# A two-layer gated block: attention rebuilt with scores in row tiles, the mask as a matmul product, key sums on TensorE and the inverse by VectorE's reciprocal

## The chip, the cores and the metric

The kernel runs on one core of one Trainium2 chip. A core has five engines with queues of their own: TensorE (PE, with its weight loads as PEld), VectorE (DVE), ScalarE (ACT), GpSimd (POOL) and SyncE (SP), which issues DMAs here. They meet only in semaphores. The metric is device microseconds of one execution; less is better. The times are the median of several runs, and one execution was profiled.

## What is computed

The input is 32 sequences of 64 tokens with 128 features, a context of the same shape, and a mask over the keys of each sequence. The first layer is cross attention with 16 heads of 8 features, followed by a mixture of experts; the second layer is an mLSTM cell followed by a quantised feed-forward with a convolution. Each part adds its result to the running x, times the tanh of a gate. The change is in the first part alone, which reads:

```
q = layernorm(x) @ Wq + bq;   k = ctx @ Wk + bk;   v = ctx @ Wv + bv      # 16 heads of 8
p = softmax(where(mask, q @ k.T * 8 ** -0.5, -1e9))                       # 64 x 64 per head
x = x + tanh(g_xattn[0]) * ((p @ v) @ Wo + bo)
logits = layernorm(x) @ Wr                                                # for the experts
```

The layer norms have no scale, and all data are fp32.

## The kernel before

Three functions follow each other with a barrier between them: `attention`, `experts`, and `cell_and_feed_forward`. `attention` is hand-scheduled: for each engine one block lists its instructions in order, and every hand-off is a wait on a semaphore. The 2048 tokens are 16 tiles of 128 (`T`), taken in pairs: `U` = 8 units of 4 sequences (`UB`). Each engine's block runs a loop over `step`; in a step, one unit gets its scores, the one before it its weighted sum, the one before that its output projection and second layer norm, and the one before that its router logits.

In a step TensorE makes the scores of each of the four sequences by one matmul (`scores`, L548): the stationary operand holds the queries twice (`q2`, heads of one parity kept in each half, the rest zero), the moving one the keys eight times (`k8`), each copy zero outside one pair of heads, so one matmul over all 128 features gives 16 heads x 64 queries on 128 partitions x 8 groups of 64 keys. ScalarE makes these two queries and eight key copies out of PSUM (L416, L419). VectorE then scales the scores and takes the minimum with a mask tile (`score_max`, L676), takes the row maxima (L680), and after the exponential the row sums (L687) and their inverses (L690). GpSimd subtracts the maxima (`subtract_max`, L345) and multiplies with the inverses (`divide`, L350). TensorE transposes the probabilities (L566), ScalarE copies them to SBUF (L430), TensorE multiplies them with the values (`attend`, L580; the output lies on four column tiles of 32 partitions), ScalarE copies the result (`attended`, L425), and TensorE projects it (`project_out`, L588). VectorE adds bias and residual in two passes (`residual`, L695 and L699) and applies both layer norms (`apply0` L649, `apply1` L669), whose inverse deviations GpSimd computes as a power (`rstd0` L331, `rstd1` L339). At the end VectorE ranks the experts of the first ten tiles (`rank`, L111 to L115), four in step 8 and six in step 9; the other six are ranked in the next function.

Of the kernel before, what the change touches and what calls it, by code (L numbers as in the profile page):

```python
# [25 lines left out]
AX_X = mybir.AxisListType.X  # L26

# [176 lines left out]
def attention(nc, b):  # L204
# [5 lines left out]

    NJ = 2 * NG
    CLEAR = NS // 3
    QK = 2 + NJ

    with ExitStack() as ctx:
        def sb(name, shape, dt=F32):
# [3 lines left out]
        (s.wqkv_in, s.wo_in, s.cols_in, s.rows_in, s.gates_in, s.mask_in, s.wr_in, s.consts, s.picks, s.wo_perm,  # L220
         s.tg_done, s.wT_mm, s.wT_copy, s.ctxT_mm, s.ctxT_copy, s.bvb_done, s.bo_mm, s.bob_done, s.maskf, s.st0, s.mv0,
         s.ve0, s.rs0, s.xn0, s.xT_mm, s.xT_copy, s.q_mm, s.qk, s.sc_mm, s.smin, s.smax, s.ssub, s.sexp, s.ssum, s.rec,
         s.probs, s.v_mm, s.v_copy, s.pt_mm, s.pt_copy, s.pv_mm, s.at_copy, s.wo_mm, s.res_t, s.res_x, s.st1, s.mv1,
         s.ve1, s.rs1, s.xn1, s.x2_mm, s.x2_copy, s.lg_mm, s.lg_copy, s.earlier, s.rank) = semaphores(nc, b, "att", """
            wqkv_in wo_in cols_in rows_in gates_in mask_in wr_in consts picks wo_perm tg_done wT_mm wT_copy ctxT_mm
            ctxT_copy bvb_done bo_mm bob_done maskf st0 mv0 ve0 rs0 xn0 xT_mm xT_copy q_mm qk sc_mm smin smax ssub sexp
            ssum rec probs v_mm v_copy pt_mm pt_copy pv_mm at_copy wo_mm res_t res_x st1 mv1 ve1 rs1 xn1 x2_mm x2_copy
            lg_mm lg_copy earlier rank""")
        x_in = semaphores(nc, b, "att", "x_in0 x_in1 x_in2 x_in3")
        ctx_in = semaphores(nc, b, "att", "ctx_in0 ctx_in1 ctx_in2 ctx_in3")  # L230
        bank, X, ctx_tok, ctxT, ident, half_c, tg, xT2, lg = (
            b.bank, b.X, b.ctx_tok, b.ctxT, b.ident, b.half_c, b.tg, b.xT2, b.lg)
        w_nat = sb("w_nat", [P, 5, D])
        wT = sb("wT", [P, 5, D])
# [4 lines left out]
        half = sb("half", [P, 2])  # L239
        pair = sb("pair", [P, NJ])  # L240
        bias_q = sb("bias_q", [P, 2])
        bias_k = sb("bias_k", [P, NJ])
        mask_i = sb("mask_i", [P, NB, S], I32)
        maskf = sb("maskf", [P, NB, S])
# [10 lines left out]
        q2 = sb("q2", [P, 2, UB, 2 * S])  # L255
        k8 = sb("k8", [P, 2, NJ, UT])
        sc = sb("sc", [P, UB, NJ, S])
        smx = sb("smx", [P, UB, NJ])
        pr = sb("pr", [P, 2, UB, NJ, S])
        den = sb("den", [P, 2, UB * NJ])  # L260
        rec = sb("rec", [P, 2, UB * NJ])
        pt = sb("pt", [P, UB, NG * P])
        v32 = sb("v32", [P, 2, UB * NG, 2, 2, 2, DK])
        aT = sb("aT", [P, 2, UT])
        res = sb("res", [P, 2, D])
# [7 lines left out]
        def _(sp):  # L273
# [6 lines left out]

            tokens(0)
# [3 lines left out]
            for hh in range(2):  # L285
                sp.dma_start(mask_i[S * hh:S * hh + S, :, :], b.mask.rearrange("b q k -> q b k")).then_inc(s.mask_in, 16)
# [3 lines left out]
            tokens(1)  # L290
            sp.dma_start(wr_sb[:, :], b.wr).then_inc(s.wr_in, 16)
            tokens(2)
            tokens(3)
# [13 lines left out]
            sp.wait_ge(s.consts, 6)  # L307
# [7 lines left out]
        def _(pool):  # L315
# [5 lines left out]
            one(pool.memset(v32[:, :, :, :, :, :, :], 0.0))  # L321
            one(pool.memset(empty[:, :, :], 0.0))
            one(pool.memset(empty[:, :, TO:TO + 1], NOWHERE))
# [36 lines left out]
            for step in range(U + 2):  # L360
                for bi in range(UB):
                    if 1 <= step <= U:
                        divide(step - 1, bi)
                    if bi == 0 and step >= 1 and step + 2 < U:
                        rstd0(step + 2)
# [9 lines left out]
        def _(act):  # L375
# [70 lines left out]
            for step in range(U + 3):  # L446
# [12 lines left out]
                if now:  # L459
                    values(step)  # L460
# [1622 lines left out]
```

## Time and profile before

| | |
|---|---|
| median of three runs | 422.24 us (421.46 to 422.94) |
| profiled execution, its own time | 422.39 us |
| its span, first to last instruction | 420.7 us |
| TensorE busy | 328.5 us (78%) |
| VectorE busy | 296.5 us (70%) |
| ScalarE busy | 209.8 us (50%) |
| GpSimd busy | 239.0 us (57%) |
| mean granted TensorE clock | 0.896 |

The shares are means over three stages with different limits, so they say little about one of them. The first stage, `attention`, ends where GpSimd's first instruction of `experts` starts, at 138.26 us. In the views below L and a number is a line of the kernel; a buffer's name stands without its number; a time at the row's start is in us from the span's start, and the number after it is how long the instruction, or the merged run of "x" instructions, was busy. One fp32 matmul of the program stands as two instructions in the trace.

### The profile page before, as it was taken

Reading aid. Unit: us, or ns where it says so; the run is one execution under the profiler, and the core shown is the slowest. Engines: PE = TensorE matmul, PEld = TensorE weight load, DVE = VectorE, ACT = ScalarE, POOL = GpSimd, SP = SyncE. Lnnn points to the kernel's source line nnn. Section 1 sums busy time; section 2 is a strip of 40 time slices with the busy share of each in tenths; the row PEclk is TensorE's granted clock in tenths of the full one; section 3 lists DMA queues with packets and bytes.
Section 4 is the critical chain, followed back from the end, with each engine's and each line's share of the span. In section 5 each row is a group of like instructions: output and inputs, shape, how many; then the busy total and the mean of one; then the engine's idle time right before and its main releaser. Section 6 shows DMA issues by size and latency. Waiting matters only on the chain. (4 is left out here: it accounts for less than half of the span.)

```text
span 420.7 us, 7909 instructions
## 1 busy us (share of the span) xinstructions
PE 328.5 (78%) x2543; PEld 231.2 (55%) x2543; DVE 296.5 (70%) x839; ACT 209.8 (50%) x548; POOL 239.0 (57%) x261
## 2 busy tenths in 40 slices
PE   4668897878675499900999999963459999999995
PEld 3345565546453366900999999953336635454443
DVE  3597999998887898350488656624954988776853
ACT  2679878786652064000555555633116728465342
POOL 5256787776582647773075667750698891333300
PEclk9989989998997599955899999995558999999998
DMA  9999800000000001113710001007000000000001
GB/s 162 275 338 241 131 3 1 2 2 2 1 2 2 0 25 48 51 51 106 174 42 27 30 31 38 27 17 199 1 0 2 2 1 0 2 2 26 26 1 52
DMA packets 38435, 22.51 MB, mean 54 GB/s; under 512 B 8770, under 2 KB 36074, under 8 KB 38394
## 3 DMA queue, kind: packets, MB, share of 16 engines
q1 hardware_dynamic: 35690, 17.57, 18.1%
q0 software_dynamic: 2272, 4.24, 3.1%
q8 instruction: 21, 0.34, 0.4%
q10 hardware_dynamic: 432, 0.20, 0.2%
q14 instruction: 20, 0.16, 0.1%
HBM read 14.12 MB, written 8.33 MB: 53 GB/s over the span
## 5 line engine op out<-in xcount | busy, mean ns | idle before, releaser
L915 ACT ACTIVATE hs<-bank,w_now 128x128 f32<-128x128 f32 x156 | 44.6, 369 | 66.1 <-PE bank L986 66.1
L893 POOL DMA_INDIRECT tokens_y<-xs,to_i x39 | 49.0, 1255 | 39.3 <-DVE xs L1164 24.6
L345 POOL TENSOR_TENSOR pr<-sc,smx 128x512 f32<-128x512 f32 x32 | 33.4, 1044 | 29.5 <-DVE smx L680 29.5
L548 PE MATMUL bank<-k,q 128*128 128x512 f32 x64 | 37.5, 672 | 11.4 <-ACT k L419 9.6
L986 PE MATMUL bank<-xsT,w_now 128*128 128x128 f32 x312 | 45.3, 290 | 0.9 <-DVE xsT L1158 0.7
L1651 PE MATMUL bank<-f_w1T,f_xs 128*64 128x512 f32 x192 | 44.7, 600 | 0.6 <-ACT f_xs L1433 0.3
L1153 DVE TENSOR_SCALAR w_now<-w_all 128x1156 f32 x39 | 30.1, 771 | 18.0 <-DVE xs L1164 17.0
L986 PEld LDWEIGHTS bank<-xsT,w_now 128*128 128x128 f32 x312 | 39.5, 198 | 4.6 <-DVE xsT L1158 3.1
L886 POOL DMA_INDIRECT slots_x<-x2n,slot_i x32 | 33.5, 1048 | 14.6 <-issue 9.4
L996 PE MATMUL bank<-w_now,hs 128*128 128x128 f32 x312 | 41.3, 275 | 0.3 <-ACT hs L915 0.3
L996 PEld LDWEIGHTS bank<-w_now,hs 128*128 128x128 f32 x312 | 38.1, 192 | 0.5 <-ACT hs L915 0.5
L350 POOL TENSOR_TENSOR pr<-pr,rec 128x512 f32<-128x512 f32 x32 | 34.3, 1076 | 0.0
L419 ACT ACTIVATE k<-bank,bias_k,pair 128x256 f32<-128x256 f32 x64 | 32.5, 573 | 0.2
L1302 POOL TENSOR_SCALAR w_all<-w_all,dim_head 128x512 f32<-128x512 f32 x16 | 25.8, 1625 | 3.2 <-ACT w_all L1394 3.2
L676 DVE SCALAR_TENSOR_TENSOR sc<-bank,maskf 128x512 f32<-128x512 f32 x32 | 21.7, 677 | 8.0 <-PE bank L548 6.6
L1446 ACT ACTIVATE f_hs<-bank 128x512 f32<-128x512 f32 x16 | 9.6, 598 | 34.3 <-PE bank L1653 31.3
L979 PE MATMUL bank<-ident,xs 128*128 128x128 f32 x39 | 10.9, 285 | 19.9 <-DMA xs<-slots_x 19.9
L430 ACT ACTIVATE pt<-bank 128x512 f32<-128x512 f32 x32 | 19.2, 599 | 13.4 <-PE bank L566 13.4
L566 PEld LDWEIGHTS bank<-ident,pr 128*128 128x128 f32 x128 | 16.3, 148 | 15.2 <-issue 10.2
L434 ACT ACTIVATE pr<-pr 128x512 f32<-128x512 f32 x32 | 20.4, 637 | 7.5 <-POOL pr L345 7.2
L1651 PEld LDWEIGHTS bank<-f_w1T,f_xs 128*64 128x64 f32 x192 | 12.9, 136 | 20.2 <-issue 18.9
L680 DVE TENSOR_REDUCE smx<-sc 128x8 f32<-128x512 f32 x32 | 22.0, 686 | 1.1
(274 smaller groups left out, 742.7 us busy)
## 6 DMA issues: line engine op xcount, KB each, us to landing
slots_x<-empty SPq DMA_DIRECT2D x3, 845.0 KB, 13.5
xs<-slots_x SPq DMA_DIRECT2D x3, 780.0 KB, 8.6
w_all<-in_L_ffn_Wfc SPq DMA_DIRECT2D x8, 256.0 KB, 6.0
w_all<-in_L_ffn_Wproj SPq DMA_DIRECT2D x8, 256.0 KB, 5.9
X<-in_x SPq DMA_DIRECT2D x4, 256.0 KB, 4.2
ctx_tok<-in_ctx SPq DMA_DIRECT2D x4, 256.0 KB, 4.6
mask_i<-in_mask_BxSxS_ik SPq DMA_DIRECT2D x2, 512.0 KB, 7.0
xT<-tokens_y SPq DMA_DIRECT2D x4, 256.0 KB, 4.6
```

The source lines that it names most:

```text
L345: pool.tensor_tensor(pr[:, u % 2, bi, :, :], sc[:, bi, :, :], smx[:, bi, :].unsqueeze(2).to_broadcast([P, NJ, S]), ALU.subtract).then_inc( ...
L350: pool.tensor_tensor(pr[:, u % 2, bi, :, :], pr[:, u % 2, bi, :, :], rec[:, u % 2, NJ * bi:NJ * bi + NJ].unsqueeze(2).to_broadcast([P, NJ, ...
L419: act.activation(k8[:, u % 2, i, :], bank[0][:, UT:2 * UT], ACT.Identity, bias=bias_k[:, i:i + 1], scale=pair[:, i:i + 1]).then_inc(s.qk, 1)
L548: pe.matmul(bank[4 + bi][:, :].rearrange("p (i k) -> p i k", k=S), q2[:, u % 2, bi, :], k8[:, u % 2, :, S * bi:S * bi + S], start=True, st ...
L886: pool.indirect_dma_start(b.slots_x, bass.IndirectOffsetOnAxis(ap=slot_i[:, t, k:k + 1], axis=0), b.x2n[:, t, :], None).then_inc(s.scatter ...
L893: pool.indirect_dma_start(b.tokens_y, bass.IndirectOffsetOnAxis(ap=to_i[:, j:j + 1], axis=0), xs[:, j, 0:D], None, bounds_check=2 * TOK - ...
L915: mm = act.activation(hs[:, j % 2, c, :], bank[2 + j % 2][:, P * c:P * c + P], ACT.Gelu_apprx_tanh, bias=w_now[:, j % 3, W_B + c:W_B + c + 1])
L986: mm = pe.matmul(bank[2 + j % 2][:, P * c:P * c + P], w_now[:, j % 3, W_UP + P * c:W_UP + P * c + P], xsT[:, j % 3, :], start=True, stop=True)
L996: mm = pe.matmul(bank[6 + j % 2][:, 0:D], hs[:, j % 2, c, :], w_now[:, j % 3, W_DN + D * c:W_DN + D * c + D], start=c == 0, stop=c == NC - 1)
L1153: dve.tensor_scalar_mul(w_now[:, j % 3, :], w_all[:, bass.ds(e, 1), :].rearrange("p a n -> p (a n)"), 1.0).then_inc(s.w_copy, 1)
L1302: pool.tensor_scalar_mul(qm[:, h, r], xT[:, r], b.dim_head[:, h:h + 1]).then_inc(s.qm, 1)
L1651: pe.matmul(bank[4 + t % 2][S * b2:S * b2 + S, :], xs[:, 2 * t + b2, tap:tap + S], w1T[:, tap, :], start=tap == 0, stop=False)
```

## The change

Only `attention` is changed. What it does:

- **Scores.** The 128 partitions of queries and keys are taken as four groups of 32 (`r`), each with four heads. For each sequence and group there is one matmul over 32 partitions, 16 in a unit, on row tiles of TensorE; the group's scores go to PSUM bank 4 + r. Queries and keys now need two copies each, `q2` and `k2`, instead of two and eight.
- **Mask.** `maskb` holds -2^60 in bf16 where a key is masked. Ahead of the score matmuls, four bf16 matmuls with a doubled identity (`twice`) write it into the four banks, and the scores add to it. The mask is loaded in three pieces; the last two are converted on GpSimd (`mask_rest`).
- **Softmax.** VectorE takes the maxima straight from PSUM and subtracts them out of PSUM into `pr`. The scale moves into the exponential. The key sums come from TensorE: eight matmuls with `ones32` on column tiles give each sum repeated over the partitions of its head, in bank 3. `normalise` takes VectorE's reciprocal of these 128x256 values out of PSUM and multiplies the weighted values with it, which takes the place of `sums`, `divide` and `attended`.
- **Moved.** `apply0` (from the third unit on), `apply1` and the addition of the output bias to x go to GpSimd. The copies of the transposed x and x2 go from ScalarE to VectorE. ScalarE loads its tables by hand, once ahead of its weight DMAs and once after the tanh. The permutation of Wo falls away. The ranking of the second six tiles stands behind the last logits.

```diff
-    QK = 2 + NJ
+    QK = 4
+    UNSCORED = -2.0 ** 60
...
+            masks(slice(0, UB), s.mask_in)
...
+            masks(slice(UB, NB // 2), mask_rest_in[0])
...
+            def mask_rest(i):
+                pool.wait_ge(mask_rest_in[i], 32)
+                bs = slice(UB if i == 0 else NB // 2, NB // 2 if i == 0 else NB)
+                pool.tensor_scalar(maskb[:, bs, :], mask_i[:, bs, :], 0.0, UNSCORED, ALU.is_equal, ALU.mult).then_inc(s.maskb_rest, 1)
...
-            for step in range(U + 2):
-                for bi in range(UB):
-                    if 1 <= step <= U:
-                        divide(step - 1, bi)
+            for u in range(U):
+                if u + 3 < U:
+                    add_bias(u + 3)
+                rstd1(u)
+                apply1(u)
+                if u + 5 < U:
+                    rstd0(u + 5)
+                    apply0(u + 5)
...
+            tables(0)
             for i, w in enumerate((b.wq, b.wk, b.wv)):
                 act.dma_start(w_nat[:, i, :], w).then_inc(s.wqkv_in, 16)
...
+            def exps(u, r):
+                act.wait_ge(s.ssub, NG * u + r + 1)
+                act.activation(pr[:, u % 2, r, :, :], pr[:, u % 2, r, :, :], ACT.Exp, scale=SCALE0).then_inc(s.sexp, 1)
...
+            tables(6)
...
+            def scores(u):
...
+                pe.wait_ge(s.qk, QK * u + QK)
+                pe.wait_ge(s.v_copy, 2 * u + 2)
+                ge(pe, s.ssub, NG * u)
+                for r in (0, 2, 1, 3):
+                    h = slice(S * (r // 2), S * (r // 2) + S)
+                    pe.matmul(bank[4 + r][:, :].rearrange("p (b a k) -> p b a k", b=UB, a=2),
+                              twice[h, :, :].rearrange("p a q -> p (a q)"),
+                              maskb[h, UB * u:UB * u + UB, :].unsqueeze(2).to_broadcast([S, UB, 2, S]), start=True, stop=False)
+                for bi in range(UB):
+                    for r in range(NG):
+                        g = slice(32 * r, 32 * r + 32)
+                        mm = pe.matmul(bank[4 + r][:, P * bi:P * bi + P].rearrange("p (a k) -> p a k", a=2),
+                                       q2[g, u % 2, bi, :, :].rearrange("p a q -> p (a q)"),
+                                       k2[g, u % 2, :, S * bi:S * bi + S], start=False, stop=bi == UB - 1)
+                mm.then_inc(s.sc_mm, 1)
...
+            def sums(u):
+                pe.wait_ge(s.pt_copy, NG * u + NG)
+                for a2 in range(2):
+                    for r in range(NG):
+                        mm = pe.matmul(bank[3][32 * r:32 * r + 32, 0:UT].rearrange("p (b q) -> p b q", b=UB), ones32[:, a2, :],
+                                       pt[:, r, :, a2, :], start=a2 == 0, stop=a2 == 1)
+                mm.then_inc(s.den_mm, 1)
...
+            def score_max(u, r):
+                dve.wait_ge(s.sc_mm, u + 1)
+                dve.tensor_reduce(smx[:, r, :], bank[4 + r][:, :].rearrange("p (i k) -> p i k", k=S), AX_X, ALU.max).then_inc(s.smax, 1)
...
+            def subtract_max(u, r):
+                dve.wait_ge(s.smax, NG * u + r + 1)
+                ge(dve, s.pt_mm, NG * (u - 2) + r + 1)
+                dve.tensor_tensor(pr[:, u % 2, r, :, :].rearrange("p b (a k) -> p (b a) k", k=S),
+                                  bank[4 + r][:, :].rearrange("p (i k) -> p i k", k=S),
+                                  smx[:, r, :].unsqueeze(2).to_broadcast([P, NJ, S]), ALU.subtract).then_inc(s.ssub, 1)
...
+            def normalise(u):
+                dve.wait_ge(s.den_mm, u + 1)
+                dve.reciprocal(inv[:, :], bank[3][:, 0:UT]).then_inc(s.den_inv, 1)
+                dve.wait_ge(s.den_inv, u + 1)
+                dve.wait_ge(s.pv_mm, u + 1)
+                ge(dve, s.wo_mm, u - 1)
+                dve.tensor_tensor(aT[:, u % 2, :], bank[1][:, 0:UT], inv[:, :], ALU.mult).then_inc(s.at_done, 1)
```

The order in the queues is written anew. On VectorE, in a middle step, this stands in a row before, from the logits copy (L703) of one unit to the last score pass (L676 on bank7) of another:

```order
L703 COPY lg<-bank6 128x16
L657 BN_STATS st1<-X 128x6 x2
L662 BN_AGGR mv1<-st1 128x2 x2
L649 TENSOR_SCALAR xn<-X,mv,rs 128x128 x2
L676 SCALAR_TENSOR_TENSOR sc<-bank6,maskf 128x512
L680 TENSOR_REDUCE smx<-sc 128x8
L687 TENSOR_REDUCE den<-pr 128x8
L690 RECIPROCAL rec<-den 128x8
L636 BN_STATS st<-X 128x6 x2
L641 BN_AGGR mv<-st 128x2 x2
L676 SCALAR_TENSOR_TENSOR sc<-bank7,maskf 128x512
```

And this after, from the first maximum (L709) to the last subtraction (L714); `inv` is the reciprocal's result:

```order
L709 TENSOR_REDUCE smx<-bank4 128x8
L745 COPY lg<-bank0 128x16
L714 TENSOR_TENSOR pr<-bank4,smx 128x512
L709 TENSOR_REDUCE smx<-bank5 128x8
L709 TENSOR_REDUCE smx<-bank6 128x8
L714 TENSOR_TENSOR pr<-bank5,smx 128x512
L709 TENSOR_REDUCE smx<-bank7 128x8
L720 RECIPROCAL inv<-bank3 128x256
L724 TENSOR_TENSOR aT<-bank1,inv 128x256
L714 TENSOR_TENSOR pr<-bank6,smx 128x512
L714 TENSOR_TENSOR pr<-bank7,smx 128x512
```

The sums and inverses of single sequences, the scaling by mean and deviation and the pass with the mask are gone from between the maxima; the subtractions and one wide reciprocal with its product stand there.

On TensorE, at the start of a middle step before, the four score matmuls (L548, two of them here) are spread between transposes (L566), projections and weighted sums (L580):

```order
L548 MATMUL bank4<-k8,q2 128x512
L588 MATMUL bank1<-wT,aT 128x128 x2
L518 MATMUL bank6<-ident,x2n 128x128 x2
L566 MATMUL bank2<-ident,pr 128x128 x4
L535 MATMUL bank0<-xT,wT 128x256
L536 MATMUL bank0<-ctxT,wT 128x256
L548 MATMUL bank5<-k8,q2 128x512
L566 MATMUL bank3<-ident,pr 128x128 x4
L580 MATMUL bank1<-pt,v32 32x64 x8
L527 MATMUL bank6<-wr_sb,xT2 128x8 x2
```

After, the x2 and x transposes lead to all masks and scores in one block (L570, L576):

```order
L528 MATMUL bank<-ident,x2n 128x128 x2
L520 MATMUL bank<-ident,xn 128x128 x2
L570 MATMUL bank<-maskb,twice 128x512 x4
L576 MATMUL bank<-k,q 128x128 x16
L591 MATMUL bank<-ident,pr 128x128 x4
L538 MATMUL bank<-wr_sb,xT 128x8 x2
```

The scores of a unit are now one group with one semaphore at its end, where before each sequence's matmul released VectorE by itself.

Later in the same step, after, the sums (L598) and all weighted values (L611) of the unit before stand together, followed by the next transposes, values and output projection (L619):

```order
L545 MATMUL bank<-xT,wT 128x256
L546 MATMUL bank<-ctxT,wT 128x256
L598 MATMUL bank<-pt,ones 32x256 x8
L611 MATMUL bank<-pt,v 32x64 x32
L591 MATMUL bank<-ident,pr 128x128 x4
L554 MATMUL bank<-wT,ctxT 64x64 x8
L619 MATMUL bank<-wT,aT 128x128 x2
```

Before, the weighted values of a sequence came after its own transposes, and there was no sum.

## Rows read from the trace of the kernel before

**Rows 1.** Busy us of PE, PEld, DVE, ACT, POOL by stretch, then clock and DMA

```profile
69.58:82.97 13.39, 10.82 (x122) 7.34 (x121) 13.08 (x33) 10.81 (x26) 10.13 (x13) 1.00 0.01 2
...
96.36:111.30 14.94, 11.99 (x119) 7.86 (x118) 11.89 (x26) 10.54 (x25) 9.27 (x10) 0.89 0.01 2
```

**Rows 2.** VectorE's timeline, one step: start, us, engine, line, op, out<-in

```profile
69.58 0.65 DVE L676 SCALAR_TENSOR_TENSOR sc<-bank,maskf 128x512 f32<-128x512 f32 x1
...
70.86 0.41 DVE L695 TENSOR_TENSOR res<-bank,bo_bc 128x256 f32<-128x256 f32 x1
...
72.99 0.69 DVE L680 TENSOR_REDUCE smx<-sc 128x8 f32<-128x512 f32 x1
73.59 0.17 DVE L703 COPY lg<-bank 128x16 f32<-128x16 f32 x1
73.67 0.48 DVE L657 BATCH_NORM_STATS2 st<-X 128x6 f32<-128x128 f32 x2
...
74.29 0.84 DVE L649 TENSOR_SCALAR xn<-X,mv,rs 128x128 f32<-128x128 f32 x2
...
79.96 1.46 DVE L669 TENSOR_SCALAR x2n<-X,mv,rs 128x128 f32<-128x128 f32 x2
...
82.97 0.65 DVE L676 SCALAR_TENSOR_TENSOR sc<-bank,maskf 128x512 f32<-128x512 f32 x1
```

**Rows 3.** Groups by line on VectorE: count, busy us, mean ns of one

```profile
L690 DVE RECIPROCAL rec<-den 128x8 f32<-128x8 f32 x32 | 6.5, 203 | 1.1
...
L1066 DVE RECIPROCAL gate<-gate 128x16 f32<-128x16 f32 x1 | 0.3, 252 | 0.0
```

**Rows 4.** TensorE's timeline in the same step

```profile
70.19 1.02 PE L548 MATMUL bank<-k,q 128*128 128x512 f32 x2
71.05 0.60 PE L566 MATMUL bank<-ident,pr 128*128 128x128 f32 x4
71.58 0.45 PE L580 MATMUL bank<-pt,v 128*32 128x64 f32 x16
71.96 0.61 PE L527 MATMUL bank<-wr_sb,xT 128*128 128x8 f32 x4
```

**Rows 5.** TensorE's timeline in the last stage, column halves

```profile
380.13 2.79 PE L1651 MATMUL bank<-f_w1T,f_xs 128*64 128x512 f32 x12
382.75 0.39 PE L1653 MATMUL bank<-b,ones_bf 65*64 65x512 bf16 x2
```

**Rows 6.** Groups by line on ScalarE from 56 to 97 us

```profile
L419 ACT ACTIVATE k<-bank,bias_k,pair 128x256 f32<-128x256 f32 x24 | 12.3, 572 | 0.1
...
L425 ACT ACTIVATE aT<-bank 128x256 f32<-128x256 f32 x3 | 1.2, 403 | 0.0
```

**Rows 7.** Groups by line on GpSimd

```profile
L1302 POOL TENSOR_SCALAR w_all<-w_all,dim_head 128x512 f32<-128x512 f32 x16 | 25.8, 1625 | 3.2 <-ACT w_all L1394 3.2
...
L331 POOL TENSOR_TENSOR rs<-ve,half_c 128x2 f32<-128x2 f32 x8 | 5.7, 714 | 0.7
```

**Rows 8.** Timeline of all engines, head of the stage

```profile
2.20 1.28 ACT L390 ACT_TABLE_LOAD   x1 [2.20 <-issue]
...
11.40 3.76 ACT L419 ACTIVATE k<-bank,bias_k,pair 128x256 f32<-128x256 f32 x8
...
18.44 0.69 DVE L676 SCALAR_TENSOR_TENSOR sc<-bank,maskf 128x512 f32<-128x512 f32 x1 [0.70 <-PE bank L548]
...
30.20 0.69 DVE L676 SCALAR_TENSOR_TENSOR sc<-bank,maskf 128x512 f32<-128x512 f32 x1 [0.29 <-issue]
```

**Rows 9.** Timelines of VectorE and GpSimd, end of the stage

```profile
111.30 0.65 DVE L676 SCALAR_TENSOR_TENSOR sc<-bank,maskf 128x512 f32<-128x512 f32 x1
...
134.00 0.55 DVE L111 TENSOR_TENSOR sc<-lg 128x384 f32<-128x384 f32 x1
...
136.95 0.17 DVE L703 COPY lg<-bank 128x16 f32<-128x16 f32 x1
...
138.26 0.20 POOL L860 MEMSET cnt<- 128x128 f32 x1 [4.81 <-POOLq L88]
```

More of the change, by code:

```diff
@@ L279, in tokens, with masks @@
                 sp.dma_start(ctx_tok[:, 4 * q:4 * q + 4, :], cf[:, 4 * q:4 * q + 4, :]).then_inc(ctx_in[q], 16)
+            def masks(bs, sem):
+                for hh in range(2):
+                    sp.dma_start(mask_i[S * hh:S * hh + S, bs, :], b.mask[bs, :, :].rearrange("b q k -> q b k")).then_inc(sem, 16)
             tokens(0)
@@ new lines, in _ @@
+            for step in range(U + 1):
+                now, before, later = step < U, 1 <= step, step + 1 < U
+                if before:
+                    probs_transposed(step - 1, 0)
+                if step == 1:
+                    act.wait_ge(s.wT_mm, 2)
+                    act.activation(wT[:, 3, :], bank[1][:, 0:D], ACT.Copy).then_inc(s.wT_copy, 1)
+                if before:
+                    exps(step - 1, 2)
+                    probs_transposed(step - 1, 1)
+                    exps(step - 1, 3)
@@ L497, in _, with project_out @@
+            def project_out(u):
+                pe.wait_ge(s.at_done, u + 1)
+                for i in range(2):
+                    mm = pe.matmul(bank[1][:, D * i:D * i + D], aT[:, u % 2, P * i:P * i + P], wT[:, 3, :], start=True, stop=True)
+                mm.then_inc(s.wo_mm, 1)
             pe.wait_ge(s.consts, 2)
@@ new lines, in _ @@
+            values(0)
+            for step in range(U + 3):
+                now, before, later = step < U, 1 <= step <= U, step + 1 < U
+                if 2 <= step < U + 2:
+                    project_out(step - 2)
+                if before:
+                    transpose_probs(step - 1, 1)
+                if 3 <= step:
+                    transpose_x2(step - 3)
+                if later:
+                    transpose_x(step + 1)
+                if now:
+                    scores(step)
+                if step == 1:
+                    pe.wait_ge(s.wT_copy, 3)
+                    pe.wait_ge(s.bvb_done, 1)
+                    pe.matmul(bank[1][:, 0:D], bv_bc[:, :], wT[:, 3, :], start=True, stop=True).then_inc(s.bo_mm, 1)
+                if before:
+                    transpose_probs(step - 1, 2)
+                if 3 <= step:
+                    router(step - 3)
+                if before:
+                    transpose_probs(step - 1, 3)
+                if later:
+                    project(step + 1)
+                if before:
+                    sums(step - 1)
+                    attend(step - 1)
@@ L628, in _ @@
+                if later:
+                    values(step + 1)
         @block.vector
@@ L773, in _ @@
-                if now:
-                    sums(step, 2)
-                    sums(step, 3)
-                if step == U + 1:
+                if step == U + 2:
+                    dve.wait_ge(s.lg_copy, U)
                     rank(slice(4, RANKED))
```

565 lines of the change are left out of this document (254 added, 311 removed).

## The prediction, made before the changed kernel was run

> **What bounds the kernel now.** I read the busy times by stretch first. They show that the attention stage is a loop of equal steps, one for each pair of token tiles, and that in a middle step of 13.39 us VectorE is busy for 13.08, TensorE for 10.82, ScalarE for 10.81 and GpSimd for 10.13 [rows 1]. Then the timeline of VectorE in that step: from the first pass of one step to the first pass of the next none of its instructions has idle time in front [rows 2]. So VectorE sets the pace, and a change pays there exactly what it takes off VectorE's queue, until another engine or a round trip is longer. In a later step the granted clock was 0.89 instead of 1.00, and the step took 14.94 us [rows 1]: TensorE is the next one behind. Last I read the two ends of the stage: the first score pass of step 0 starts at 18.44, that of step 1 at 30.20, that of step 7 at 111.30, and the next stage's first GpSimd instruction at 138.26 [rows 2, 8, 9]. The six middle intervals are 81.1 us. All that follows 138.26 is the same code in both kernels.
>
> **What the change does to VectorE, per step.** I price by start to start in its queue, since that is what the step is made of. A 512-wide pass followed by something that doesn't wait for it takes 73.59 - 72.99 = 0.60 [rows 2]. Before, there were twelve such passes (mask and scale, maximum, sum, each four times), many followed by their own reader. Now there are eight, four maxima and four subtractions, both reading PSUM. The trace has no maximum out of PSUM, but a pass over the same 512 scores out of PSUM took 0.65 where it started the step [rows 2], so I take 0.61: 4.9. The two layer-norm statistics cost 74.29 - 73.67 = 0.62 each: 1.24 [rows 2]. Logits copy 0.08 [rows 2]. The residual is one pass out of PSUM instead of two, and two 256-wide copies out of PSUM come over from ScalarE; the nearest row is the 256-wide sum out of PSUM, 0.41 [rows 2]: 3 x 0.41 = 1.2. The normalising product is a fourth: 0.4. Both "apply" passes go to GpSimd; the second cost 1.46 for its two instructions [rows 2].
>
> The new piece with an open price is one reciprocal of 128x256 out of PSUM. Small ones took 203 ns for 8 elements and 252 ns for 16 [rows 3]: 6.1 ns for each further element, so 252 + 240 x 6.1 = 1.72 us. Bounds: at the rate of a plain 512-wide pass it would be 0.3 us, at the whole 252 / 16 = 15.8 ns an element 4.0 us. I take 1.72, as the slope is the only thing the two rows have in common. The Trainium skill ("VectorE: DVE Perf Modes", section "First, the fixed hardware budget") says that the reciprocal is an iterative divide with a repeat count of 8; an estimate by that page at eight cycles of its 0.96 GHz clock is 2.1 us plus the fixed part, and the time would be about 396. The slope in the rows is below eight such cycles, so the trace does not bear that out.
>
> Sum: 4.9 + 1.24 + 0.08 + 1.2 + 0.4 + 1.72 = 9.55 us a step, against 13.39.
>
> **What it does to TensorE, per step.** Four score matmuls of 512 columns leave; one took 71.05 - 70.19 = 0.86 [rows 4], so 10.82 - 3.44 = 7.4 stay. In their place come 16 matmuls of 128 columns (the same 2048 columns) on row tiles of 32 partitions, four mask matmuls of 512 bf16 columns on row halves, and eight sum matmuls of 256 columns (2048 once more) on column tiles of 32. Column tiles do run beside each other here: six fp32 matmuls of 512 columns in alternating column halves took 382.75 - 380.13 = 2.62 [rows 5], against 6 x 0.86 = 5.2 in a row; eight of 64 columns on four column tiles took 71.96 - 71.58 = 0.38 [rows 4], against 0.86 for 512 columns. So the sums cost between 0.9 (four abreast) and 1.5 (the ratio 2.3 of the short ones): 1.0. Row tiles are in no row of this trace. Their bounds are 0.86 and 3.44 for the scores, and 0.6 to 1.3 for the masks, whose nearest row is the bf16 pair that is done in about 0.39 [rows 5]. As four row tiles write four different banks, I take the column tiles as the pattern: 1.1 and 0.6. Sum: 7.4 + 1.1 + 0.6 + 1.0 = 10.1 of busy time, with pipeline tails in it that the next group covers.
>
> The change also switches the tile shape about seven times in a step. The kernel before switches too, around each column-tiled group: there the four transposes ahead of one take 71.58 - 71.05 = 0.53 [rows 4], 0.1 over half a score matmul's 0.86. So I charge at most 0.1 a switch, 0.7 a step, and leave it inside the 10.1. The Trainium skill ("TensorEngine Tiling (Array Packing)", section "Key Properties") says that a change of tiling mode drains TensorE, which speaks against this change. By the row such a drain is 0.1 or less and leaves 393; at 0.5 each, my guess at a long one, seven would add 2.8 a step and give about 411.
>
> **Other engines.** ScalarE goes from ten query and key passes to four and gives three copies to VectorE: 10.8 - 6 x 0.57 - 3 x 0.4, about 6.2 [rows 1, 6]. GpSimd loses eight 512-wide passes and takes four 128-wide scalings (at 1.63 us for 512 [rows 7], 0.4 to 0.8 each), two powers of 0.71 [rows 7] and one bias sum: 4 to 6 us. Both stay hidden while a step is near 10; if that cover went, only the last unit would feel it, which I charge in the tail.
>
> **The round trip.** The scores of step s need the last subtraction of s - 1, the maxima need all 20 matmuls (one semaphore), and the product of step s - 1 releases TensorE's next output projection. From that product: projection, four transposes, x2 and x transposes, masks and scores, about 3.4 with hand-offs; then four maxima, two subtractions, logits, reciprocal and product, 6 x 0.61 + 0.1 + 1.72 + 0.4 = 5.9. That is 9.3, just under VectorE's 9.55. With three things between 9.3 and 10.1, I take **10.0 us a step**.
>
> **The two ends.** Head: six of ten query and key passes before the first score go (in the trace eight key passes took 3.76 [rows 8], 0.47 each: -2.8), but the x copy now stands on VectorE behind the first mask piece (+1.2, estimate), and ScalarE's two value copies come before the scores (+0.8), as the mask matmuls do. I put the first pass at 17.1 instead of 18.44. A table load of 1.28 [rows 8] now stands ahead of the weight DMAs on ScalarE's queue: 0 to 1.3 later, and I take 0, since no row shows a DMA issue that waits for an activation. Step 0 then holds eight passes (5.0), a score group at the low clock and the hand-offs: 7.4 instead of 30.20 - 18.44 = 11.8. So step 1 starts at 24.5, step 2 at 34.0, step 7 at 84.0.
>
> Tail, from step 7's first pass: 6.5 to the end of its passes; last subtraction, exponential, transposes, copy, sums, reciprocal, product 6.1; ranking of four tiles, 2.0 (four sixths of six), now in VectorE's queue between that product and the last residual; residual and statistics 1.5; power and two scalings on GpSimd 2.0; transposes, copy, router, logits 1.8; and ranking of six tiles at the very end, 136.95 - 134.00 = 2.95 [rows 9], which before lay beside the last router. Together 22.9, with hand-offs 23.5, then 1.3 to the next stage: 84.0 + 24.8 = 108.8.
>
> The stage ends 138.3 - 108.8 = 29.5 us earlier. The profiled execution took 422.39 with a span of 420.7, and the median of the three runs is 422.24, so the two are the same for this purpose: 422.4 - 29.5 = **393**.
>
> **Rivals.** (1) *Row tiles don't overlap*: TensorE at 7.4 + 3.44 + 1.3 + 1.0 = 13.1 becomes the bound; 3.1 x 6.5 steps plus 2 in the head: 415. For it: no row shows a row tile. Against: column tiles overlap nearly fully [rows 5]. 7 in 100. (2) *The reciprocal at its upper price*, 4.0: VectorE at 11.85, 1.85 x 6.5 + 2.3 in the tail: 407. For: only sizes up to 16 were seen. 5 in 100. (3) *Slower than before*: TensorE's granted clock falls to its lower level (1.2 of 2.4 GHz) through the steps. A clock of 0.89 already cost 1.55 us in a step where VectorE was the bound [rows 1]; at the lower level 10.1 becomes 20, and 10 x 6.5 more gives 458. It decides from a step of 10 + 29.5 / 6.5 = 14.5 us, a mean clock near 0.7. Against: the clock was 1.00 in a step with TensorE 81% busy [rows 1], and it will be busier. 4 in 100. (4) *Better*: every wait falls behind VectorE, 9.55 a step and an earlier head: 387 or less. Inside the forecast down to 386; beyond that 4 in 100. (5) *It doesn't do what it says*: the queue gets lighter, but a wait that I have not seen holds the step at 13.4, and only the ends gain: 415, with rival 1.
>
> **Numbers.** Forecast 393, own range 386 to 403 (steps of 9.5 to 11.5), 80 in 100. The range 385 to 408 takes in the reciprocal's upper price; left out are the row-tile rival, the clock and the far good end. Within 0.3% is about what a measurement of this kernel can tell from no change: faster 0.95, same 0.01, slower 0.04.
>
> **What would show it.** In the profile after: a step near 10 us with VectorE busy over 90% of it; a reciprocal row near 1.7 us; 16 score matmuls inside about 1.1 us; sums near 1.0; steps 0 and 1 starting near 17 and 24.5; the next stage near 109. It is wrong if the score group lasts 3 us, if the reciprocal is far from 1.7, if VectorE shows gaps of over 1 us a step in front of its maxima, or if the clock sinks through the steps.

## The result, and the profile after

| | before | after |
|---|---|---|
| median | 422.43 us (421.46 to 422.94) | 401.10 us (397.40 to 403.33) |
| profiled execution | 422.39 us | 397.40 us |
| its span | 420.7 us | 395.7 us |
| first instruction of the next stage | 138.26 us | 113.34 us |

The ratio is 0.949, with an interval of 0.941 to 0.957. A second series gave 397.9 us (396.6 to 400.7), ratio 0.938 (0.930 to 0.946). The forecast was 393, the range 385 to 408. In the profiled executions 24.9 of the 25.0 us lie in the attention stage, so nothing was gained or lost behind it. An execution more than 1.5% above the fastest of its kernel is left out of the medians below; there are two of them.

Two lines of the page after, the busy times and the granted clock in 40 slices:

```profile
PE 306.8 (78%) x2894; PEld 224.1 (57%) x2894; DVE 269.3 (68%) x771; ACT 180.2 (46%) x461; POOL 209.0 (53%) x240
...
PEclk9989999999757998559999999965569999999999
```

The steps by stretch: length, busy us of PE, PEld, DVE, ACT, POOL, clock, DMA. A stretch goes from one unit's first maximum to the next one's.

```profile
17.70:27.44 9.74, 6.57 (x72) 4.80 (x72) 6.00 (x14) 6.49 (x14) 4.06 (x6) 0.86 1.16 299
27.44:39.08 11.64, 10.02 (x169) 7.65 (x170) 9.65 (x22) 7.83 (x16) 8.88 (x11) 0.97 1.10 319
39.08:48.39 9.31, 8.24 (x162) 6.41 (x161) 9.24 (x21) 7.09 (x15) 8.77 (x14) 1.00 1.20 192
...
67.91:77.45 9.54, 8.72 (x165) 6.81 (x166) 8.90 (x18) 7.09 (x14) 3.45 (x6) 1.00 0.01 3
```

[rows 1] had 13.39 us for such a step; now the later one takes 9.54, and VectorE is busy 8.90 of it, where it was busy 13.08 of 13.39. The first two steps, 9.74 and 11.64 us, are no better than that although VectorE has little to do in the first of them. VectorE's timeline of the 9.54 us step, which answers to [rows 2]:

```profile
67.91 0.69 DVE L709 TENSOR_REDUCE smx<-bank 128x8 f32<-128x512 f32 x1
68.82 0.17 DVE L745 COPY lg<-bank 128x16 f32<-128x16 f32 x1 [0.21 <-PE bank L538]
...
71.90 1.75 DVE L720 RECIPROCAL inv<-bank 128x256 f32<-128x256 f32 x1
73.68 0.42 DVE L724 TENSOR_TENSOR aT<-bank,inv 128x256 f32<-128x256 f32 x1
74.02 1.28 DVE L714 TENSOR_TENSOR pr<-bank,smx 128x512 f32<-128x512 f32 x2
...
77.45 0.69 DVE L709 TENSOR_REDUCE smx<-bank 128x8 f32<-128x512 f32 x1 [0.31 <-PE bank L576]
```

The reciprocal is the row at 71.90. Idle time stands ahead of the maxima (0.31) and of the logits copy (0.21). TensorE in the same step, against [rows 4]:

```profile
70.17 1.07 PE L598 MATMUL bank<-pt,ones 128*32 128x256 f32 x16
...
74.16 0.71 PE L619 MATMUL bank<-wT,aT 128*128 128x128 f32 x4 [0.82 <-DVE aT L724]
...
75.67 0.61 PE L570 MATMUL bank<-maskb,twice 64*128 64x512 bf16 x4
76.21 1.17 PE L576 MATMUL bank<-k,q 32*128 32x128 f32 x32
77.31 0.55 PE L591 MATMUL bank<-ident,pr 128*128 128x128 f32 x3
```

Its one wait is 0.82 us for the product `aT`, which VectorE started at 73.68. Masks start to start take 0.54, the 32 records of the scores 1.10 (77.31 - 76.21). So the loop through both engines closes: 6.25 us from VectorE's first maximum to TensorE's projection (74.16 - 67.91), and 3.29 from there through transposes, masks and scores to the next first maximum (77.45 - 74.16).

The head, all engines:

```profile
5.84 2.66 POOL L378 MEMSET v<- 128x3072 f32 x1
5.97 2.56 DVE L763 TENSOR_SCALAR bias_q<-odd,cols 128x2 f32<-128x2 f32 x1 [0.69 <-DMA cols<-in_L_xattn_bv]
...
6.23 2.43 DVE L692 TENSOR_SCALAR xn<-X,mv,rs 128x128 f32<-128x128 f32 x2
...
8.72 0.69 PE L520 MATMUL bank<-ident,xn 128*128 128x128 f32 x2 [2.24 <-DVE xn L692]
...
23.68 0.63 PE L591 MATMUL bank<-ident,pr 128*128 128x128 f32 x4 [2.57 <-ACT ctxT L424]
...
30.41 3.65 POOL L375 TENSOR_SCALAR maskb<-mask_i 128x1024 bf16<-128x1024 int32 x1
...
33.65 0.63 PE L509 MATMUL bank<-ident,ctx_tok 128*128 128x128 f32 x4 [1.29 <-DVE inv L720]
...
36.29 0.18 DVE L685 BATCH_NORM_AGGREGATE mv<-st 128x2 f32<-128x6 f32 x1 [0.74 <-POOL xn L345]
```

Three places to see: a scaling of 128x128 on VectorE that took 2.43 us beside GpSimd's fill of the values' tile; TensorE's 2.57 us of waiting for a context copy by ScalarE; and in step 1 both TensorE's wait for the reciprocal (1.29) ahead of a context transpose and VectorE's for GpSimd's `xn` (0.74), which was queued behind 3.65 us of masks. The tail:

```profile
97.87 1.76 DVE L720 RECIPROCAL inv<-bank 128x256 f32<-128x256 f32 x1 [2.10 <-PE bank L598]
...
100.00 0.42 DVE L112 TENSOR_TENSOR a_better<-lg 128x256 f32<-128x256 f32 x1
...
102.29 0.48 DVE L730 SCALAR_TENSOR_TENSOR X<-bank,tg,X 128x256 f32<-128x256 f32 x1
...
104.94 1.58 POOL L369 TENSOR_SCALAR x2n<-X,mv,rs 128x128 f32<-128x128 f32 x2
...
107.30 0.42 DVE L741 COPY xT<-bank 128x256 f32<-128x256 f32 x1 [2.91 <-PE bank L528]
...
108.84 0.17 DVE L745 COPY lg<-bank 128x16 f32<-128x16 f32 x1 [1.11 <-PE bank L538]
109.05 0.56 DVE L112 TENSOR_TENSOR a_better<-lg 128x384 f32<-128x384 f32 x1
...
113.34 0.20 POOL L900 MEMSET cnt<- 128x128 f32 x1 [6.82 <-POOLq L89]
```

VectorE waits 2.10 us for the last sums; between the product (99.66) and the residual (102.29) stand five ranking passes, and behind the last logits another five, which the next stage waits for.

### The profile page after: what moved, and what is told of

Read it like the earlier page. It is cut to its first block and busy times, and to the rows that moved or that the text cites. A ratio compares the mean times of both kernels' runs of the same rounds, so it can differ in the third digit from the quotient of the medians.

```text
span 395.7 us, 8378 instructions
## 1 busy us (share of the span) xinstructions
PE 306.8 (78%) x2894; PEld 224.1 (57%) x2894; DVE 269.3 (68%) x771; ACT 180.2 (46%) x461; POOL 209.0 (53%) x240
## 5 line engine op out<-in xcount | busy, mean ns | idle before, releaser
L709 DVE TENSOR_REDUCE smx<-bank 128x8 f32<-128x512 f32 x32 | 21.2, 683 | 5.8 <-PE bank L576 5.8
L591 PE MATMUL bank<-ident,pr 128*128 128x128 f32 x128 | 20.1, 282 | 3.4 <-ACT ctxT L424 2.6
L1198 DVE COPY xsT<-bank 128x128 f32<-128x128 f32 x39 | 11.0, 284 | 16.5 <-PE bank L1019 16.5
L714 DVE TENSOR_TENSOR pr<-bank,smx 128x512 f32<-128x512 f32 x32 | 21.2, 682 | 0.1
L361 POOL TENSOR_SCALAR ve<-mv 128x2 f32<-128x2 f32 x8 | 1.8, 231 | 31.7 <-DVE mv L705 31.7
L1204 DVE TENSOR_TENSOR xs<-bank,w_now 128x128 f32<-128x128 f32 x39 | 11.3, 290 | 9.9 <-PE bank L1036 8.6
L591 PEld LDWEIGHTS bank<-ident,pr 128*128 128x128 f32 x128 | 14.4, 145 | 5.5 <-issue 3.1
```

The costliest lines, as they stand in the source:

```text
L591: mm = pe.transpose(bank[2 + r % 2][:, P * bi:P * bi + P], pr[:, u % 2, r, bi, :], ident[:, :])
L709: dve.tensor_reduce(smx[:, r, :], bank[4 + r][:, :].rearrange("p (i k) -> p i k", k=S), AX_X, ALU.max).then_inc(s.smax, 1)
L714: dve.tensor_tensor(pr[:, u % 2, r, :, :].rearrange("p b (a k) -> p (b a) k", k=S), bank[4 + r][:, :].rearrange("p (i k) -> p i k", k=S), ...
```

## The experiments

Where nothing else is said, a time is compared with 397.9 us, the kernel after in the first series below. The series ran on different chips, on which the kernel before took 425.7, 426.5, 426.1 and 423.0 us. So totals of different series that are 1 or 2 us apart show no difference, and the steps are read from the profiles. "Step 3" is the step of unit 3, from its first maximum to the next unit's.

**What sets a step.** First the kernel once more:

> The changed kernel as it is, once more, so that the kernels beside it have a base on the same chip. Its four times so far lie between 397.4 and 403.3 us, with mean granted clocks of 0.884 to 0.896, where the kernel before stayed within 421.5 to 422.9. If the spread lies in the attention stage, its second and third step, in which the profiled run had the low clock, should differ between runs; if it lies behind it, the stage's end at 113.3 us should stand and the rest move. Forecast: 398 to 403 us, and the attention stage within 1 us of 113.3.

397.9 us; the stage ends at 113.43, and the first maxima of the steps lie within 0.2 us of those of the first profile. Then the reciprocal, twice and almost not at all:

```diff
                 dve.wait_ge(s.den_mm, u + 1)
+                dve.reciprocal(inv_b[:, :], bank[3][:, 0:UT])
                 dve.reciprocal(inv[:, :], bank[3][:, 0:UT]).then_inc(s.den_inv, 1)
```

> The reciprocal of the key sums runs twice in each step (once more into a tile that nobody reads). Theory: VectorE sets the step (8.95 us busy of 9.54 in the fifth), so each of eight more reciprocals of 1.75 us comes on top: +14 us, a step of 11.3. Rival: the step is set by the round between the engines, in which TensorE, 8.72 busy of 9.54, has the larger part, and VectorE has room: then less than half of it, +3 to +7.

418.4 us, +20.5. Two of its steps by stretch, and TensorE's wait in the third:

```profile
54.40:65.60 11.20, 8.76 (x165) 6.85 (x166) 10.93 (x23) 7.13 (x14) 4.34 (x7) 1.00 0.01 3
65.60:78.11 12.51, 10.08 (x165) 7.60 (x165) 10.47 (x20) 7.12 (x14) 7.08 (x12) 0.87 0.01 2
```

```profile
86.08 0.71 PE L620 MATMUL bank<-wT,aT 128*128 128x128 f32 x4 [2.44 <-DVE aT L726]
```

With the clock at 1.00 a step is 11.20 us, 1.66 longer than 9.54: nearly the whole second reciprocal (1.70). So the rival's half, that VectorE has room there, falls. It doesn't yet tell VectorE's queue from a round trip through both engines, as the reciprocal lies on both. The excess over 14 us goes with the clock: TensorE now waits 2.44 us a step for the product, and the granted clock fell to a mean of 0.87 in the step after 65.60, which took 12.51. It did not fall in each step with that wait, as the one before it shows.

```diff
             norm0(0)
+            dve.memset(inv[:, :], 1.0)
...
-                dve.reciprocal(inv[:, :], bank[3][:, 0:UT]).then_inc(s.den_inv, 1)
+                dve.reciprocal(inv[:, 0:2], bank[3][:, 0:2]).then_inc(s.den_inv, 1)
```

> The reciprocal shrinks from 256 columns to 2; the product then multiplies by ones, so the heads are left undivided. It takes some 1.55 us off VectorE in each of eight steps. If VectorE alone set the step, -12.4 us. My theory is that TensorE stands right behind it: it is busy 8.72 of 9.54 us, so the step can fall by 0.8 only and the gain stops at some -6.5 us, with VectorE waiting for the scores in each step.

393.4 us, -4.5. A late step:

```profile
71.20:79.84 8.64, 8.64 (x165) 6.79 (x165) 7.39 (x18) 6.94 (x14) 3.23 (x6) 1.00 0.01 2
```

8.64 us with TensorE busy 8.64: the floor is where it was expected. The total gained less than the expected 6.5. The profiled execution (395.6 us) has its first maxima at 19.05 instead of 17.70, a stop of TensorE up to 50.40 us (below), and a clock of 0.75 in the step behind it, which took 11.30 us.

```diff
-                for r in (0, 2, 1, 3):
...
-                    pe.matmul(bank[4 + r] ..., twice[h ...], maskb[h ...], start=True, stop=False)
...
-                                       ... start=False, stop=bi == UB - 1)
+                                       ... start=True, stop=True)
```

> The four products that lay the mask under the scores are left out, so nothing is masked. TensorE loses 0.53 us a step at the full clock. Theory (VectorE sets the step): only VectorE's wait of 0.3 us for the scores can go, -1 to -2.5 us in all. Rival (TensorE sets it): -0.53 x 8 and more at the low clock, -4 to -5 us.

393.1 us, -4.8. Of the 4.5 us by which the stage ends earlier, 1.7 came in step 0 (8.00 us instead of 9.74), where the clock stayed at 1.00. In step 2, where VectorE was busy 9.24 of 9.31 us, masks off took 0.01: there VectorE's own queue is at its limit as well. In the later steps, with one layer norm less on VectorE, masks off took 0.41 and 0.69, so VectorE's queue alone doesn't set those. But TensorE doesn't either:

```profile
55.70:64.83 9.13, 8.20 (x161) 6.57 (x160) 8.79 (x20) 7.28 (x14) 5.71 (x9) 1.00 0.02 4
64.83:73.68 8.85, 7.98 (x160) 6.42 (x160) 8.72 (x19) 7.17 (x14) 3.23 (x5) 1.00 0.01 3
```

In a step of 9.13 TensorE is busy 8.20, and waits 0.83 to 0.87 for the product as before. What shrank by the 0.4 to 0.7 us is a path through both engines: product, projection, transposes, masks, scores, maxima, subtractions, reciprocal, product. In the step of 8.85 VectorE has only 0.13 idle left, so its queue is the next limit.

```diff
-                for bi in range(UB):
-                    for r in range(NG):
+                for r in range(NG):
+                    for bi in range(UB):
```

> The 16 score products of a step go row tile by row tile (four in row tile 0, then four in 1, ...) and not around the four row tiles. Theory: products in different row tiles run beside each other, which is what makes 16 of them cost 1.11 us; in one row tile after another they take up to four times as long, some 2 to 3.4 us more a step, of which 0.8 us hides behind TensorE's wait for the product: +10 to +20 us. Rival: TensorE starts a product each 35 ns in any order, and nothing changes (under 1 us).

413.8 us, +15.9. TensorE's timeline in one step:

```profile
62.84 0.71 PE L619 MATMUL bank<-wT,aT 128*128 128x128 f32 x4 [0.82 <-DVE aT L724]
...
64.89 2.82 PE L576 MATMUL bank<-k,q 32*128 32x128 f32 x32
67.64 0.55 PE L591 MATMUL bank<-ident,pr 128*128 128x128 f32 x3
```

The score products take 2.75 us from start to start instead of 1.10, and the step is 11.18 instead of 9.54: 1.65 against 1.64. None of it hid behind TensorE's wait for the product, which is 0.82 as before. A wait that stays when its engine gets 1.65 us more to do is part of the round trip, not room in it. In this run the products of one row tile also write one PSUM bank in a row; which of the two, tile or bank, must alternate isn't separated.

**The head.**

```diff
-            rstd0(0)
             one(pool.memset(v32[:, :, :, :, :], 0.0))
+            rstd0(0)
```

> GpSimd zeroes the values' tile ahead of the first variance step, in its idle time from 1.7 us, and not at 5.84 us. Theory: the fill was what held three VectorE passes for 2.4 to 2.6 us each; they fall to 0.2, 0.2 and 0.6 us, the first transpose of x comes about 1.7 us earlier than 8.72 us, and the first maxima 1 to 1.8 us earlier than 17.7 us. Rival: the passes wait for their data (the bias columns) and are as long as before; or the transfers of the context set the first maxima, which stay at 17.7 us.

397.0 us, and the first maxima at 17.50 instead of 17.70. VectorE's bias pass and scaling, and TensorE's first transposes and scores:

```profile
5.99 0.23 DVE L763 TENSOR_SCALAR bias_q<-odd,cols 128x2 f32<-128x2 f32 x1 [0.66 <-DMA cols<-in_L_xattn_bv]
...
6.25 0.60 DVE L692 TENSOR_SCALAR xn<-X,mv,rs 128x128 f32<-128x128 f32 x2
```

```profile
7.20 0.66 PE L520 MATMUL bank<-ident,xn 128*128 128x128 f32 x2 [0.73 <-ACT wT L457]
...
15.35 2.09 PE L576 MATMUL bank<-k,q 32*128 32x128 f32 x32
```

The fill did hold VectorE: 0.60 us without it, 2.43 with it, and the transposes start at 7.20 instead of 8.72. But then masks and scores ran at the lower level of the clock, the scores 2.09 us instead of 1.17, and the 1.5 us were nearly gone at the first maxima.

```diff
                 if now:
                     exps(step, 0)
+                if step == 0:
+                    ctx_transposed(1)
...
-                if step == 0:
-                    ctx_transposed(1)
```

> In step 0 ScalarE copies the second quarter of the context right behind the first exponentials, and not last. Theory: TensorE's 2.57 us of waiting at 23.68 us falls by about 1 us (ScalarE's second exponentials and value copies come next), so step 1 starts 1 us earlier; if TensorE keeps the full clock for the scores and masks through it (0.9 against 0.5 and 2.1 against 1.1 us at 24.5 us), it is 2 us more: first maxima of step 1 at 24.5 to 26.5 us against 27.4. Rival: ScalarE's queue as a whole sets step 1, and nothing changes.

The first maxima of step 1 came at 26.16 instead of 27.44, those of step 2 at 37.77 instead of 39.08; by step 3 (48.25 against 48.39) it was gone, as TensorE stopped for 0.74 us up to 47.72 and the scores took 2.32 us instead of 1.10, and the stage ended at 113.50. 396.9 us.

```diff
-            add_bias(0)
-            mask_rest(1)
             rstd0(3)
             apply0(3)
+            add_bias(0)
             add_bias(1)
...
             add_bias(2)
+            mask_rest(1)
             for u in range(U):
```

> GpSimd makes the masks of the second half behind the work of steps 0 to 2 and not ahead of the norm of step 3 (3.65 us at 30.41 us), and it makes that norm ahead of the bias sums, in the 7.57 us in which it waits for the bias. Theory: VectorE's two waits for GpSimd in step 1 (0.74 and 0.60 us) go, and step 1 shrinks by 1.3 us. Rival: TensorE's transposes of the context and ScalarE's copies, at the same time, set that step: under 0.3 us.

VectorE's two waits for GpSimd are gone, and step 1 takes 11.59 us instead of 11.64: the rival. What holds it then is the first row here, TensorE's wait for the reciprocal ahead of the context's transpose, 1.65 us now instead of 1.29; ScalarE's copy of it, the keys and the values follow in a row, and the masks wait 0.40 us for the last of them.

```profile
35.36 0.63 PE L509 MATMUL bank<-ident,ctx_tok 128*128 128x128 f32 x4 [1.65 <-DVE inv L720]
...
48.78 1.16 PE L576 MATMUL bank<-k,q 32*128 32x128 f32 x28
51.53 0.49 PE L576 MATMUL bank<-k,q 32*128 32x128 f32 x4 [1.59 <-issue]
...
53.27 1.09 PE L591 MATMUL bank<-ident,pr 128*128 128x128 f32 x4
```

The time was 400.2 us, and the other rows show why this profile was long: ahead of the last 4 of 32 score records TensorE stands for 1.59 us, waiting for no engine. Then it runs at the lower clock (transposes at 53.27 take 1.09 us). The two steps:

```profile
40.74:52.07 11.33, 8.67 (x161) 6.64 (x162) 9.32 (x21) 7.15 (x15) 7.78 (x13) 1.00 0.99 142
52.07:62.63 10.56, 10.32 (x165) 8.14 (x166) 9.41 (x22) 7.04 (x14) 4.06 (x7) 0.84 0.21 60
```

**The tail.**

```diff
+                if step == U:
+                    dve.wait_ge(s.earlier, 2)
+                    rank(slice(0, 4))
                 if before:
                     normalise(step - 1)
...
-                if step == U:
-                    dve.wait_ge(s.earlier, 2)
-                    rank(slice(0, 4))
-                if step == U + 2:
-                    dve.wait_ge(s.lg_copy, U)
+                if step == U + 1:
+                    dve.wait_ge(s.lg_copy, U - 1)
                     rank(slice(4, RANKED))
```

> VectorE's ten ranking passes at the end of the stage move: the five of tiles 0 to 3 ahead of the last reciprocal, where VectorE waits 2.10 us for the sums, and the five of tiles 4 to 9 to the place behind the last mean, where it waits 2.91 us for the transposes. The first five (2.25 us) stand ahead of the last residual today, the second five (2.9 us) ahead of the barrier. Theory (the tail is one chain through VectorE, POOL and TensorE, and each pass on it counts): the attention stage ends some 4 us earlier, at 109 us. Rival (the chain runs through POOL and TensorE and the barrier waits for another engine): under 1 us.

395.3 us, ratio 0.925 (0.920 to 0.929). In the two later kernels that hold this edit the stage ends 22.96 and 23.04 us after unit 7's first maximum, instead of 26.57: -3.6. In this run's own profile, a long execution of 400.3 us, it is 22.97. The two groups of passes take 2.29 and 2.92 us, so not all of that was gained; GpSimd's last scalings became longer beside the second group (last section).

**The stops.**

```diff
             sp.wait_ge(s.consts, 11)
+            sp.wait_ge(s.sc_mm, 5)
```

> SyncE holds the clearing of the slots (two transfers of 845 KB) and the loads for the later stages until the scores of step 4 are done (some 57 us), so few transfers run between 40 and 57 us. In five of eight profiled runs of these kernels TensorE stood for 0.7 to 2.4 us between two score products near 50 us without waiting for an engine or a tile (in four of them ahead of the last 4 of 32), and where it stood long the granted clock then fell for some 6 us. Theory: TensorE waits there for its own instructions, whose fetch shares the transfer engines with these loads; without them no such stop occurs at that place, the attention stage ends at 113 us or earlier in the profiled run, and the times lie within 2 us of each other, near 397. Rival: the stops have another source, and the scatter of 397 to 403 us stays.

397.2 us (396.4 to 399.3 over six, 2.9 us where 2 were expected; the kernel after had 396.6 to 403.3 over eight). The profile has no stop after 20 us, and steps 2 to 6 take 9.30, 9.54, 9.50, 9.54 and 9.32. Its stage still ends at 114.19, as its first maxima stand at 19.07: the first scores ran at the lower clock. One profile without a stop would show little, as some of the others have none either. The transfers alone don't make a stop: here they run from 59 to 78 us, at a DMA share of 1.06 in step 4, and TensorE goes through. What the loads do change is in the trace's DMA packets, among them those of a queue called "instruction" that brings 16 KB at a time: its third packet starts 2.97 us after step 2's first maximum here and 2.91 in the last run below, and 4.7 to 8.5 us after it in the eleven other profiles. The stops (last section) follow such packets. So they are likely part of the scatter; the clock of the first scores (first maxima at 17.7 or 19.1 us in one or the other profile) is likely another part.

**Together.** Step 1 was thought to have two covers, waits that lie over one another so that taking off one shows only the other. The ranking and GpSimd edits as above, and the context's transposes moved:

```diff
             def transpose_ctx(q):
...
-                if q == 3:
-                    pe.wait_ge(s.den_inv, 1)
+                if q:
+                    pe.wait_ge(s.ssub, NG * (q - 1) + 2)
                 for i in range(4):
-                    mm = pe.transpose(bank[2 + q % 2] ...
+                    mm = pe.transpose(bank[5 if q else 2] ...
...
                 if later:
                     values(step + 1)
+                if step < 3:
+                    transpose_ctx(step + 1)
```

> The changed kernel with three edits together: the ranking passes earlier (alone -3.6 us from the last first maxima to the next stage); the late masks later on GpSimd (alone nothing); and the second to fourth quarters of the context transposed at the end of steps 0 to 2 into the bank of row tile 1, which is free there, so that no transpose of probabilities waits for their copies, and none of them waits for the reciprocal. Theory: step 1 (11.6 us) had two covers over one another, GpSimd's norm behind the masks and the context's transposes behind the reciprocal (1.29 us of waiting); with both off it falls to about 9.7, and step 0 by 1.2 us. Forecast: 390 to 393 us where the changed kernel has 398. Rival: step 1 is held by VectorE's own work (9.65 us busy), and only the ranking is gained: 394 to 395.

391.9 us, ratio 0.922 (0.916 to 0.927). Step 0 takes 7.88 us, step 1 10.05, in which TensorE stood for 1.18 up to 30.47. With the loads held as well:

> The three edits of the run before (391.9 us, 390.2 to 394.8) together with the late loads held until the scores of step 4 are done. Theory: TensorE's stops without a waiter near 30 and 50 us need the transfers beside them; the one near 30 us (1.18 us in the run before) stays, since the experts' weights still come in then, the one near 50 us is gone, and the time is 390 to 392 us with less scatter. Rival: the held loads and the clearing come back as a wait at the end of the stage or in the next one, +1 us or more.

```profile
19.09:26.96 7.87, 6.12 (x72) 4.31 (x73) 5.90 (x14) 6.35 (x14) 5.49 (x8) 1.00 1.13 316
26.96:36.61 9.65, 8.85 (x165) 6.84 (x166) 9.47 (x23) 7.77 (x16) 7.12 (x10) 1.00 1.08 323
...
45.91:55.45 9.54, 8.72 (x165) 6.80 (x165) 9.29 (x23) 7.08 (x14) 5.73 (x9) 1.00 0.02 3
```

391.2 us (389.9 to 391.7), ratio 0.922 (0.916 to 0.927): 7.87 and 9.65 us for steps 0 and 1, and less scatter than without the hold (390.2 to 394.8). The stop near 30 us, expected to stay, isn't in this profile. By their ratios this kernel and the one before it are equally fast, and the fastest here.

## Why the prediction was right or wrong

- **The step** was taken as 10.0 us, from three terms: VectorE 9.55, TensorE 10.1, round trip 9.3. From step 2 to step 6 a step is 9.54 on average ((86.77 - 39.08) / 5). Measured in the same order: 8.90 (9.24 where the first norm is still in it), 8.72, 9.54. The term that sets the later steps is the one that was thought to be just covered, and its size was nearly right: 5.9 and 3.4 for its two parts, measured 6.25 and 3.29. That VectorE's 9.55 is the step is chance: it counts two layer norms in every step, and the first is done by step 3. TensorE's 10.1 was 1.4 too long, not in the new pieces but in the 7.4 that was to stay, of which some 6.2 are left (8.72 less 1.10, 0.54 and 0.89); why isn't shown. It also leaves no place for seven changes of tile shape at 0.5 each, though no run measures them alone. Four runs bear out the round trip: one reciprocal more adds 1.66, masks off take 0.4 to 0.7, scores made 1.65 longer add 1.64, and with the reciprocal gone TensorE's 8.64 is next.
- **The reciprocal** of 128x256 was priced at 1.72 from the slope of two small rows and took 1.75. The estimate of 2.1 us, by the Trainium skill's repeat count ("VectorE: DVE Perf Modes", section "First, the fixed hardware budget"), isn't borne out.
- **Row tiles** at 1.1 us, masks at 0.6, sums at 1.0: 1.10, 0.54 and 0.89. The pattern of the column tiles [rows 5] held. That the products must alternate over row tiles (and with them over banks) is shown by the run tile by tile.
- **The head failed.** "Step 1 starts at 24.5, step 2 at 34.0" came out as 27.44 and 39.08; the first maxima at 17.1 came at 17.70. Steps 0 and 1 were summed as queues, 7.4 and 9.5, and the one-time work in them (three more quarters of the context to transpose and copy, the late masks) wasn't put into any queue. With that work moved the same steps take 7.87 and 9.65, so it is what the sum left out: 1.9 and 2.0 us. Of the first, 1.2 is the clock behind TensorE's wait of 2.57 us: masks and scores took 2.84 us (24.46 to 27.30) instead of 1.64. In step 1 taking off the late masks alone gave 0.05; the context's transposes were not moved alone, so their share by themselves isn't shown.
- **The tail** was 24.8 and is 26.57: 7.3 instead of 6.5 for the passes (94.08 - 86.77), 2.8 instead of 2.0 for GpSimd's power and scalings, 2.4 instead of 1.8 for the transposes to the logits. The two rankings at 2.0 and 2.95 took 2.29 and 2.92; moving them gives 3.6 back.
- **The sum**: +5.1 at the first maximum of step 2, -2.3 over the five steps, +1.8 in the tail: 4.5 with the fractions (113.34 - 108.8), and the profiled execution is 4.4 above 393. So the total came as near as it did partly by luck, since a step priced 0.46 too long, five times, took back nearly half of what the head lacked. The three other executions of the first series are 3 to 6 us longer. Of the profiled executions of kernels with steps of 9.54 us, the two longest, 402.5 us (late masks later) and 400.3 us (ranking earlier), both hold a stop at unit 3's scores of over 1.5 us; the three of the first series have no profile, so the stops' share in them isn't shown.
- **The rivals.** Row tiles overlap, the reciprocal is at its middle price, and the clock is 1.00 in the steady steps. The clock rival isn't empty, though: with 2.44 us of waiting per step it fell to a mean of 0.87 in one step and stayed at 1.00 in another.

## What to carry to other kernels

Before pricing queues, close the loop: write down the path from one hand-off back to itself through all engines, and compare its length with each queue's; an engine that is 90% busy and waits 0.8 us in the same place in every step may be on that path. Put one-time work of the first steps into the sum like any other, and remove all covers of a wait together before judging one. A longer wait of TensorE can cost twice, once itself and once in the clock behind it: with 0.82 us a step the clock stayed at 1.00, with 2.44 some steps fell to 0.87.

## What the hardware showed that was not expected

- TensorE stops with no semaphore to wait for: in four kernels ahead of the last 4 of the 32 score records of unit 3 (0.74, 1.59, 1.98 and 2.35 us, ending at 47.7 to 52.4), in three near 30 us (0.61, 0.98 and 1.18), while other transfers are under way (DMA share 0.99 in the stretch above). None of these is in either profile with the loads held. The DMA packets point to what it waits for: each of the seven stops ends 1.3 to 1.5 us after a 16 KB packet of the instruction queue has landed. With the late masks later the packet starts at 48.86 and takes 1.39 us, which is 5.8% of 16 engines over the 1.5 us from 48.8, and TensorE goes on at 51.53:

```profile
q8 instruction: 1, 0.02, 5.8%
```

  The Trainium skill ("Runtime: NRT & Kernel Launch", section "Instruction fetch mechanics") says that a sequencer fetches its instructions in blocks through a DMA queue of its own, mostly hidden. The stops agree with such a fetch in its kind, not in being hidden. That the fetch is what TensorE waits for is inferred from times that agree in all seven; no run moves the fetch alone.
- VectorE's pass over 128x2 took 0.23 us in the run with the fill moved and 2.56 beside GpSimd's fill, ending with it (8.53 and 8.50), while its passes out of PSUM kept their time beside 3.65 us of GpSimd's masks. The Trainium skill ("SBUF — State Buffer", section "SBUF: two separate sides") describes a pair of ports shared by the two engines, which for some of VectorE's passes is locked for a whole instruction; the trace agrees. The other way round, GpSimd's pair of scalings took 2.35 us instead of 1.58 beside VectorE's ranking passes in the last kernel (1.95 in the two others with that edit):

```profile
100.79 2.35 POOL L370 TENSOR_SCALAR x2n<-X,mv,rs 128x128 f32<-128x128 f32 x2
```

- A score product costs about 70 ns (1.10 / 16) when four row tiles, each with its bank, take turns, and 172 (2.75 / 16) when one row tile gets four in a row.
